# A fused attention and expert layer: maxima, router and the two ends of the attention rearranged

## The diff under test

Start: the keys are stacked by batch, the first batch's ahead of the queries and the second's behind them; the second batch's context values go between the first logits and into the first slot, and their remainder (26 rows) is computed for each head's rows in 128 columns instead of 512. Blocks: 13 maxima are taken two blocks ahead and 19 in the next block's first half, one query norm, two norms of the result and three of its transposes go a slot later; the router's four products over 128 rows each are not accumulated but written to four groups of 32 rows of a bank, and a product with a folding matrix, in place of a transpose, adds them. End: the two passes after the last block are replaced by a sequence by tiles of 128 tokens with a bank for each, and the softmax of the router moves from the expert half to the attention.

```diff
-        rr = sb("router_rows", [E, TB])
+        rr = sb("router_rows", [P, TB])
         tgbo = sb("gated_b_o", [P, D])
-        rw = sb("router_w", [P, DC, E])
-        rb = sb("router_b", [E, 1])
+        rw = sb("router_w", [P, DC, DH])
+        rb = sb("router_b", [P, 1])
+        fold = sb("router_fold", [P, E])
...
-        context_values = ((pw[:, :], po[:, 0]), (po[:, 1], po[:, 0]))
+        context_values = ((pw[:, :], po[:, 0]), (pw[:, :], pw[:, :]))
...
-        EARLY_MAXIMA = 19
-        STATS_AT, NORM_AT, QUERIES_AT = (0, 1), (3, 4, 5, 6), (7, 8, 9, 10)
+        EARLY_MAXIMA = 13
+        STATS_AT, NORM_AT, QUERIES_AT = (0, 1), (3, 4, 5, 7), (7, 8, 9, 10)
         OUT_AT, RESIDUAL_AT = 2, (3, 5, 7, 9)
         STAGE_AT, MAXIMA_T_AT = 11, 12
-        NORM2_AT, NORMED_AT, ROUTER_AT = (12, 12, 13, 14), (13, 13, 14, 15), (17, 18)
-        BASE_AT = (11, 12, 16, 17)
-        LATE = [1] * 9 + [2, 2] + [0] * 9
-        EARLY = [0] * 12 + [2, 2, 2, 3, 3, 2, 2, 3]
-
-        SCAN_AT = {BLKS - 1: (11, 13, 15, 17), BLKS: (2, 3, 4, 5, 6, 7, 8, 9, 10, 11)}
+        NORM2_AT, NORMED_AT, ROUTER_AT = (13, 13, 13, 14), (14, 14, 15, 15), 17
+        BASE_AT = (2, 13, 15, 16)
+        LATE = [3, 1, 0, 2, 0, 3, 1, 0, 2, 3, 1, 3, 0, 0, 0, 0, 0, 0, 0, 0]
+        EARLY = [0, 0, 0, 0, 0, 0, 0, 0, 0, 0, 0, 0, 0, 0, 3, 2, 2, 1, 3, 2]
+
+        SCAN_AT = (11, 13, 15, 17)
         scan_slots = (flat_pair(xin, 0), flat_pair(xin, 1), scan[:, 0, :], scan[:, 1, :], flat_pair(xn, 0), flat_pair(xn, 1))
         scan_in = (s_scan0[0], s_scan0[1], s_scan[0], s_scan[1], s_scan0[2], s_scan0[3])
...
-            def stack_keys():
+            def stack_keys(b, parts):

                 sp.wait_ge(stacks_ready, 1)
                 sp.wait_ge(kc_hi_done, 2)
-                for part, z in enumerate((0, 0, 1)):
+                for part in parts:
+                    z = part // 2
                     if z == 1:
                         sp.wait_ge(kc_lo_done, DC)
-                    for b in range(B):
-                        for j in range(HC):
-                            heads, at = kc[j * DH:(j + 1) * DH, z, b, :, :], slice(part * DH, (part + 1) * DH)
-                            sp.dma_start(by_chunk(ks[:, b, :, :])[at, :, j, :], heads[:, :, 0:P]).then_inc(s_keys, 16)
-                            sp.dma_start(by_chunk(kr[:, b, :, :])[at, :, j, 0:KR], heads[:, :, P:KV]).then_inc(s_keys, 16)
+                    for j in range(HC):
+                        heads, at = kc[j * DH:(j + 1) * DH, z, b, :, :], slice(part * DH, (part + 1) * DH)
+                        sp.dma_start(by_chunk(ks[:, b, :, :])[at, :, j, :], heads[:, :, 0:P]).then_inc(s_keys[b], 16)
+                        sp.dma_start(by_chunk(kr[:, b, :, :])[at, :, j, 0:KR], heads[:, :, P:KV]).then_inc(s_keys[b], 16)
...
             load_rows(0)
             load(1)
-            stack_keys()
+            stack_keys(0, (0, 1, 2))
             stack_queries(0)
+            stack_keys(1, (0,))
+            load(2)
             stack_maxima(0)
-            load(2)
+            stack_keys(1, (1, 2))
             stack_queries(1)
...
+            values_high(LAST, DC - 1)
+            exp_of(0)
+            for n in range(len(SCAN_AT), len(SCAN_AT) + 8):
+                scan_first(n)
+            last_rows_out(0)
+            for n in range(len(SCAN_AT) + 8, len(SCAN_AT) + 10):
+                scan_first(n)
+            last_rows_out(1)
+            last_router_rows(0)
+            last_rows_out(2)
+            last_router_rows(1)
+            last_rows_out(3)
+            last_router_rows(2)
+            last_router_rows(3)
+            exp_of(1)
...
             stage_maxima(0)
-            context_values_low(0)
             for t in range(TT):
                 queries_low(1, t)
-            values_abs_max(1, 0)
+            context_values_low(0)
             for n in range(EARLY_MAXIMA):
-                if n == 12:
-                    values_abs_max(1, 1)
                 maximum(1, n)
             gate_scale(0)
...
+
+            def shift_logits(n, source):
+
+                tiles = SCORED[n]
+                order.mark(dve.tensor_reduce(lmax[:, tiles], source, AX.X, ALU.max))
+                order.settled()
+                dve.tensor_tensor(shifted_rows[:, tiles, :], source,
+                                  lmax[:, tiles].unsqueeze(2).broadcast_to([P, tiles.stop - tiles.start, E]),
+                                  ALU.subtract).then_inc(shifted, 1)
+
+            def scores_of(n):
+
+                tiles = SCORED[n]
+                dve.wait_ge(exp_done, n + 1)
+                order.mark(dve.tensor_reduce(lsum[:, tiles], exp_rows[:, tiles, :], AX.X, ALU.add))
+                order.settled()
+                order.mark(dve.reciprocal(lsum[:, tiles], lsum[:, tiles]))
+                order.settled()
+                order.mark(dve.tensor_tensor(scores[:, :, tiles].rearrange("p e t -> p t e"), exp_rows[:, tiles, :],
+                                             lsum[:, tiles].unsqueeze(2).broadcast_to([P, tiles.stop - tiles.start, E]),
+                                             ALU.mult))
...
+            def last_residual(t):
+
+                dve.wait_ge(xb_ready, LAST * TT + t + 1)
+                dve.wait_ge(w_full, LAST * TT + t + 1)
+                dve.scalar_tensor_tensor(xr[:, LAST % 2, t, :], last_out[t], tgs[:, LAST % B, 1:2], xr[:, LAST % 2, t, :],
+                                         ALU.mult, ALU.add).then_inc(w_free, 1)
+                dve.wait_ge(w_free, LAST * TT + t + 1)
+                order.mark(dve.bn_stats(stats[:, 1, t, :], xr[:, LAST % 2, t, :]))
+                order.settled()
+                dve.bn_aggr(mv[:, 1, t, :], stats[:, 1, t, :]).then_inc(mv2_ready, 1)
+
+            def last_norm(t):
+
+                dve.wait_ge(rstd2_ready, LAST + t + 1)
+                at_least(dve, s_xn2st, 16 * LAST)
+                dve.wait_ge(x_full, LAST * TT)
+                dve.tensor_scalar(xn2[:, t, :], xr[:, LAST % 2, t, :], mv[:, 1, t, 0:1], rstd[:, 1, t:t + 1],
+                                  ALU.subtract, ALU.mult).then_inc(xn2_ready, 1)
+
+            values(LAST, DC - 1, 1)
+            router(LAST - 1)
+            values_low(LAST, DC - 1)
...
             def context_values_of(b, z, k):

                 out = context_values[b][z]
-                pe.matmul(out, ct[:, b, k, z * P:(z + 1) * P], wkv[:, k, :, 1, :], start=k == 0, stop=False)
+                if z == 0:
+                    pe.matmul(out, ct[:, b, k, 0:P], wkv[:, k, :, 1, :], start=k == 0, stop=False)
+                    if k == DC - 1:
+                        pe.matmul(out, ones[:, :], b_kv[:, 1, :], start=False, stop=True).then_inc(kv_full, 1)
+                    return
+                for j in range(HC):
+                    pe.matmul(out[j * DH:(j + 1) * DH, 0:P], ct[:, b, k, P + j * DH:P + (j + 1) * DH],
+                              wkv[:, k, :, 1, :].rearrange("p (c j) d -> p j c d", j=HC)[:, j], start=k == 0, stop=False)
                 if k == DC - 1:
-                    pe.matmul(out, ones[:, :], b_kv[:, 1, :], start=False, stop=True).then_inc(kv_full, 1)
+                    for j in range(HC):
+                        done = pe.matmul(out[j * DH:(j + 1) * DH, 0:P], ones[:, 0:DH],
+                                         b_kv[:, 1, :].rearrange("p (c j d) -> p j c d", j=HC, d=DH)[:, j], start=False, stop=True)
+                    done.then_inc(kv_full, 1)

             def logits_of(g, c, s):
...
                 if c == 0 and s == 0:
+                    if g == 1:
+                        pe.wait_ge(s_keys[1], KEYS_STACKED)
                     pe.wait_ge(s_qs, (g + 1) * STACKED)
                     pe.wait_ge(s_m, (g + 1) * 16 * 2)
                 at_least(pe, l_free, n - 1)
@@ -1060,21 +1194,22 @@
...
-            def router(g, c):
-
-                if c == 0:
-                    pe.wait_ge(x_free, (g + 1) * TT)
-                done = pe.matmul(pw[0:E, :], rw[:, c, :], x2t[:, c, :], start=c == 0, stop=c == DC - 1)
-                if c == DC - 1:
-                    done.then_inc(r_full, 1)
+            def router(g):
+
+                pe.wait_ge(x_free, (g + 1) * TT)
+                for c in range(DC):
+                    done = pe.matmul(pw[c * DH:(c + 1) * DH, :], rw[:, c, :], x2t[:, c, :], start=True, stop=True)
+                done.then_inc(r_full, 1)

             def router_T(g):

                 pe.wait_ge(r_rows, g + 1)
                 if exists(g + 1):
                     pe.wait_ge(v_free, (g + 1) * DC + 3)
+                if g == 0:
+                    pe.wait_ge(fold_ready, 1)
                 for t in range(TT):
-                    done = pe.transpose(ptr[:, t * E:(t + 1) * E], rr[:, t * P:(t + 1) * P], ident[0:E, 0:E])
+                    done = pe.matmul(ptr[:, t * E:(t + 1) * E], rr[:, t * P:(t + 1) * P], fold[:, :], start=True, stop=True)
...
             maxima_T(0)
             for t in range(TT):
```

(165 more changed lines are left out.)

40 lines of the change are left out of this document (19 added, 21 removed).

## The program it belongs to

```python
x = x + jnp.tanh(g_xattn[0]) * xattn(layernorm(x), ctx)     # 16 heads, softmax over 154 keys
xn = layernorm(x)
scores = jax.nn.softmax(xn @ router_w + router_b, axis=-1)   # 8 experts
G, idx = jax.lax.top_k(scores.T, 1024)
h1 = jax.nn.relu(xn[idx] @ w1 + b1); eo = h1 @ w2 + b2       # for each expert
x = x + jnp.tanh(g_ffn[0]) * scatter_add(eo * G)
```

## The kernel as it stood

| | |
|---|---|
| time, median of 3 (lowest to highest) | 1877.0 us (1875.63 to 1878.7) |
| profiled execution, and its span | 1877.45 us, 1875.7 us |
| TensorE busy in the span | 1733.5 us, 92% |
| VectorE, ScalarE, GpSimd busy | 69%, 61%, 41% |
| first logits of the first block | at 82.39 us |
| TensorE busy between 200 and 400 us (blocks in steady state) | 168.1 us |
| router logits of the last block copied out | at 495.62 us |
| waits of TensorE between two projections of the last block | 0.91, 0.92, 0.92 us |

### Profiler output for the unedited kernel

One profiled execution on the slowest core, in us unless ns is written; L12 is line 12 of the kernel. 1 busy time (PEld: TensorE's weight loads), 2 busy tenths in 40 slices (PEclk: granted clock), 3 DMA queues, 4 the chain that ended last, 5 costly groups with the idle time before them and its releaser, 6 DMA issues.

```text
span 1875.7 us, 28638 instructions
## 1 busy us (share of the span) xinstructions
PE 1733.5 (92%) x10519; PEld 870.7 (46%) x10520; DVE 1299.9 (69%) x2150; ACT 1145.3 (61%) x1740; POOL 768.0 (41%) x675
## 2 busy tenths in 40 slices
PE   7678888888687999999999999999999999999998
PEld 4245444444373444444444444444444444444443
DVE  4688877854477877768767676867767686675760
ACT  2276666666315874686587478558747856864650
POOL 2166666665213344345243343524424443442312
PEclk8769999998899999999999999999999999999999
DMA  4343334343403554463453455436346544624103
GB/s 163 69 110 98 120 120 125 98 136 136 159 19 101 181 178 102 113 185 94 122 184 114 101 145 176 113 90 190 97 124 168 152 112 95 198 55 120 50 1 45
DMA packets 126053, 223.17 MB, mean 119 GB/s; under 512 B 16555, under 2 KB 61995, under 8 KB 125919
## 3 DMA queue, kind: packets, MB, share of 16 engines
q1 hardware_dynamic: 111582, 187.82, 32.4%
q0 software_dynamic: 14336, 33.56, 9.4%
HBM read 174.00 MB, written 33.55 MB: 111 GB/s over the span
## 4 chain that ended last, share of the span: by engine, by line
PE 66%; DVE 4%; ACT 2%; issue 1%; POOL 1%; DMA 0%; POOLq 0%; ACTq 0%; DVEq 0%
PE p_results L2266 11%; PE p_results L2268 11%; PE p_results L2267 11%; PE p_products L2248 10%; PE p_products L2251 10%; PE p_products L2250 10%; PE p_tokens_T L2228 1%; ACT hidden_hi L1629 1%; ACT hidden L1629 1%; ACT weights_scanned L128 0%; PE p_tokens_T L2187 0%; DVE carried L1831 0%; PE p_tokens_T L2212 0%; ACT down_weights_hi L1604 0%; DVE onehot_p L1914 0%
## 5 line engine op out<-in xcount | busy, mean ns | idle before, releaser
L2266 PE MATMUL p_results<-down_weights_hi,hidden_hi 128*128 128x512 f16 x1024 | 388.1, 379 | 1.0 <-DVE hidden_lo L1978 1.0
L2268 PE MATMUL p_results<-down_weights_hi,hidden_lo 128*128 128x512 f16 x1024 | 388.1, 379 | 0.0
L2267 PE MATMUL p_results<-down_weights_lo,hidden_hi 128*128 128x512 f16 x1024 | 388.1, 379 | 0.0
L1629 ACT ACTIVATE hidden_hi<-hidden,b_scaled,relu_scale 128x512 f16<-128x512 f32 x256 | 206.7, 807 | 256.5 <-DVE hidden L1955 197.0
L2248 PE MATMUL p_products<-token_blocks_hi,up_blocks_hi 128*128 128x512 f16 x896 | 340.6, 380 | 11.3 <-DVE token_blocks_lo L2044 4.2
L2251 PE MATMUL p_products<-token_blocks_hi,up_blocks_lo 128*128 128x512 f16 x896 | 340.6, 380 | 0.0
L2250 PE MATMUL p_products<-token_blocks_lo,up_blocks_hi 128*128 128x512 f16 x896 | 340.6, 380 | 0.0
L1978 DVE TENSOR_TENSOR hidden_lo<-hidden,hidden_hi 128x512 f16<-128x512 f32 x256 | 211.7, 827 | 90.3 <-ACT hidden L1629 89.3
L465 POOL TENSOR_TENSOR probs<-exps,probs 128x512 f16<-128x512 f32 x160 | 188.9, 1185 | 137.7 <-ACT probs L508 136.0
L1504 POOL DMA_INDIRECT out_rows<-results,index_scatter x64 | 114.3, 1786 | 228.3 <-ACT results L1660 182.6
L1629 ACT ACTIVATE hidden<-hidden,b_scaled,relu_scale 128x512 f32<-128x512 f32 x256 | 204.8, 800 | 0.0
(11 more groups left out here) (326 smaller groups left out, 3254.3 us busy)
## 6 DMA issues: line engine op xcount, KB each, us to landing
weights_raw<-in_w SPq DMA_DIRECT2D x128, 512.0 KB, 5.0
weights_scanned<-in_w SPq DMA_DIRECT2D x118, 512.0 KB, 4.0
x_in<-in_x SPq DMA_DIRECT2D x8, 1024.0 KB, 5.3
x_rows<-in_x SPq DMA_DIRECT2D x8, 1024.0 KB, 6.0
q_stack<-q_hi SPq DMA_DIRECT2D x64, 128.0 KB, 2.7
out_rows<-x_rows SPq DMA_DIRECT2D x8, 1024.0 KB, 4.3
normed_rows<-x_normed SPq DMA_DIRECT2D x8, 1024.0 KB, 4.5
q_stack<-q_lo SPq DMA_DIRECT2D x32, 128.0 KB, 2.9
```

Of the source, the lines that this page charges most:

```text
L1629: done = act.activation(rows_of, hid[:, k, :], ACT.Relu, scale=relu_scale[:, bass.ds(e, 1)], bias=b1s[:, bass.ds(e * FC + chunk, 1)])
L2266: pe.matmul(py[:, t, :], high[:, tok], w2h[:, at, :], start=begin, stop=False)
L2267: pe.matmul(py[:, t, :], high[:, tok], w2l[:, at, :], start=False, stop=False)
L2268: done = pe.matmul(py[:, t, :], low[:, tok], w2h[:, at, :], start=False, stop=end)
```

## On the chip

The kernel now needs 1.3% less time.

The changed kernel takes 1852.27 us (median of 4, 1850.37 to 1857.64) against 1876.87 us for the kernel before beside it: a ratio of 0.9873, 95% interval 0.9851 to 0.9895, so 24.6 us less. The profiled execution took 1850.37 us, with a span of 1848.6 us (1875.7 us before).

A forecast was written before the change was run, and what follows sets the result against it. It took a chain between TensorE and VectorE to bound the kernel up to the last projection, the expert half hardly touched; 9 us, 8 us and 9.5 us sum to 26.5 us, so 1850.5 us, 8 in 10 between 1836 and 1865.

The forecast's parts named there:

- Start: Before the first logits: queries wait behind fewer key stacks, second batch's values move; about 10 us less some 1.5 us, 9 us.
- The wait of 5.03 us for the queries' low parts: At the start TensorE waits for block 0's query stack, queued behind both batches' key stacks; afterwards only the first batch's.
- Blocks: In the attention's blocks: overlapping router products and six maxima moved to the next block's first half; 1.1 us each, 8 us.
- I count on 1.1 us: Gain counted for each of seven blocks, with TensorE already waiting 14.5 us before maxima; 8 us in all.
- about 2.5 us of TensorE's work: Work to go in each block, as the router's 3.8 us of products overlap in different rows of a bank.
- End: After the last block: a bank per projection, norms and router by tile; about 11 us less 1.5 us, 9.5 us.
- the softmax of the last tiles: At the end, now ahead of the expert half; claimed to take back 1.5 us.
- The way to the other side: VectorE binds each block's first half: eight blocks 21 us longer, norms hold banks, about 1895 us; slower given 0.04.

## Looking back

### Why the prediction was right

The forecast was 1850.5 us, as a sum of 9 us at the start, 8 us in the blocks (a block is 512 tokens of the attention, in 20 slots) and 9.5 us at the end; measured are 1852.27 us. The main cause of the outcome is two of the changes: the router's four products into different row groups of a bank, and the order of the small DMAs at the start. With the router of before put back alone the kernel took 1864.86 us, 12.6 us more; with the key stacks of both batches put back ahead of the queries alone 1859.68 us, 7.4 us more, of which up to 2.0 us are a load that had once stood further back; with both 1868.09 us, so that up to 15.8 of the 24.6 us hang on them. The other 8.8 us are the place of the second batch's context values, the narrower remainder of both batches' values and the new end by tiles; they were not run apart. The table, which says what work goes into which slot, has no part in the gain: with the old table put back alone the kernel took 1849.09 us.

The total was right, and so were the two main mechanisms; its division was not. By the traces the start gave 10.3 us, the blocks 11.7 us and the end 3.6 us, and the expert half is 1.5 us shorter.

- **Start, forecast 9 us.** The second group of heads of block 0 begins 10.3 us earlier. The wait of 5.03 us for the queries' low parts came from the DMA queue, as argued: it fell to 0.65 us, and with the key stacks of both batches ahead of the queries again it was 8.1 us. Two things were not seen ahead, and nearly cancel. The first batch's remainder of values, now in 128 columns too, lets TensorE come to this wait 2.9 us sooner. And of the 13.6 us that came in at the first logits 3.3 us went at once, most of it to the clock: the second batch's context values now run while TensorE's granted clock is 0.50, their first three pairs of records in 2.07, 1.91 and 1.73 us, where pairs of the same size took 1.02 us each before, at 1.00, so 2.7 us more.
- **Blocks, forecast 8 us as 1.1 us in each of seven.** The mechanism was right, its size was not. Here "I count on 1.1 us" of "about 2.5 us of TensorE's work" is a mis-sized term: the work fell by 2.1 us a block, and with the old table a block fell from 47.57 to 45.18 us, so the saving came through whole, and not by half. With the new table it takes 45.70 us. Six blocks gave 9.2 us; the pass of the last block, which holds the seventh of the router products, gave 4.6 us, of which only 1.0 us went when the old router was put back (39.7 to 40.7 us, 44.3 us before). Block 0 lost 2.1 us: it takes 48.04 us with the new table and 45.59 us with the old, but the new one also has six maxima fewer ahead of block 0 and lets its second group begin 1.85 us sooner.
- **End, forecast 9.5 us.** This is the term that was off most: 3.6 us. The work behind the last values fell by 7.5 us, to 20.9 us, with the softmax of the last tiles taking 1.4 us in it, as foreseen (1.5 us). But a step was missing: the expert half begins when the last stores have landed, 4.2 us after the last operation, where before it was 0.3 us. With two loads of weights moved behind these stores the gap was 0.5 us and the kernel took 1847.94 us.
- **The way to the other side**, that VectorE binds the first half of each block, is there, but small: the first 12 slots of blocks 2 to 5 took 29.17 us, 28.42 us before, a growth of 0.75 us and not of 2.6 us. The 19 maxima that stand there now, six more than before, mostly replaced short waits for residuals (the additions behind the projections).

That the sum came out within 2 us is luck in part: the blocks gave 3.7 us more than was counted and the end 5.9 us less.

### What to carry to other kernels

Where a product has few output rows, write its parts of the contraction into different row groups of a bank and add them afterwards: 2.1 us less of TensorE's work in a block made the block 1.9 to 2.4 us shorter here, since each engine's order is fixed and TensorE is on the chain. When the work ahead of a barrier between stages is cut, look at which stores the barrier waits for and what is queued ahead of them. A table that trades many short waits of TensorE for few long ones need not gain: here the idle time of five blocks fell from 37.4 to 34.4 us, and the busy time on the same work rose from 188.5 to 194.1 us. Read the granted clock behind each wait.

### What the runs showed of the hardware

- Each of five waits of 2.3 us before the maxima's transposes is followed by 3.5 us at a granted clock of 0.50 to 0.57; with waits of 0.8 us at the same place the clock stayed at 1.00. A wait of 2.46 us before logits in the same kernel was followed by 1.00, so a long wait alone does not tell. The five blocks have a mean clock of 0.95 with the new table, 1.00 with the old one. The Trainium skill, "TensorE: Matmul & The Clock Gate", section "What's actually happening", names two states of the clock, full and half, set by how busy the engine has lately been; the 0.51 and 1.00 agree with the two levels. That the clock makes the new table's loss of 0.5 us a block is argued from the traces and not run apart. Against the clock as the only cause: with the old router the new table has the same waits and a clock of 0.93, yet a block takes 47.62 us, and 47.57 us with the old router and the old table. The waits for exponentials, 7.0 us in five blocks, come only with the new router and the new table together.
- Four float32 products over 128 rows, streaming 512 columns each, cover 6.4 / 6 = 1.1 us a block when they write 32 rows each to four row groups of a bank, and 22.6 / 6 = 3.8 us when they accumulate into the same 8 rows.
- Moving the router's softmax out of the expert half hardly shortened the way to the search for the best tokens: from that half's first instruction to the search's first candidates it took 5.1 us before and 4.9 us after; VectorE waits there for GpSimd, whose constants take about 4 us from the same instruction on. Where the rest of the 1.5 us lies, by which the expert half is shorter, stays open.
